# Layer norm of a cross-attention kernel: centering on ScalarE, rstd and gamma in one DVE pass

**Profile.** How to read it: one execution, slowest core, us unless ns; L and a number is a source line. 1 busy time by engine, 2 the same in 40 slices (tenths; PEclk the granted TensorE clock), 3 DMA queues, 4 the chain that set the end, 5 groups by cost and what they waited for, 6 DMA issues and landing times.

```text
span 667.5 us, 14800 instructions
## 1 busy us (share of the span) xinstructions
PE 628.5 (94%) x5217; PEld 427.1 (64%) x5217; DVE 475.5 (71%) x680; ACT 342.8 (51%) x657; POOL 479.2 (72%) x458
## 2 busy tenths in 40 slices
PE   9989999998999988999899999999899998998893
PEld 7756676666666655766666666666567665664452
DVE  4677778668687665776777776775867766666875
ACT  5524556544656444564565553654465644545470
POOL 9302686858988587685898769785896858787882
PEclk9999999999999988999999998999999998998998
DMA  8377634461365413553135532666036521321010
GB/s 304 107 200 147 145 80 83 124 138 39 92 160 125 104 26 94 135 139 86 28 96 154 142 60 77 135 113 149 11 96 153 96 55 31 96 77 36 1 57 27
DMA packets 96016, 67.04 MB, mean 100 GB/s; under 512 B 69892, under 2 KB 82192, under 8 KB 95952
## 3 DMA queue, kind: packets, MB, share of 16 engines
q1 hardware_dynamic: 95952, 66.16, 40.4%
HBM read 24.52 MB, written 3.67 MB: 42 GB/s over the span
## 4 chain that ended last, share of the span: by engine, by line
PE 75%; DVE 12%; POOL 8%; issue 4%; ACT 0%; POOLq 0%; DVEq 0%
PE ps_task L593 33%; PE ps_task L644 11%; PE ps_scores L604 10%; PE ps_scoresT L628 9%; DVE top L903 4%; PE ps_task L552 4%; POOL pair_sums L1013 3%; PE ps_scores L593 2%; PE ps_task L670 2%; POOL head_sums L1018 2%; DVE y L871 1%; DVE attn_sums L910 1%; DVE y L887 1%; DVE stats L874 1%; POOL head_sums L1021 1%
## 5 line engine op out<-in xcount | busy, mean ns | idle before, releaser
L791 ACT ACTIVATE probsT<-ps_scoresT 125x448 f32<-125x448 f32 x384 | 204.2, 545 | 226.0 <-PE ps_scoresT L628 223.5
L903 DVE TENSOR_REDUCE top<-ps_scores 112x1 f32<-112x750 f32 x256 | 235.8, 928 | 109.9 <-PE ps_scores L604 108.3
L1013 POOL TENSOR_TENSOR pair_sums<-probsT 125x672 f32<-125x672 f32 x122 | 203.2, 1666 | 137.4 <-ACT probsT L791 127.7
L628 PE MATMUL ps_scoresT<-stacks 100*125 100x224 f16 x768 | 135.9, 262 | 0.8 <-ACT probsT L791 0.4
L593 PE MATMUL ps_task<-wvT,ctxT 128*125 128x512 f16 x564 | 135.2, 379 | 0.9 <-DVE parts L859 0.9
L604 PE MATMUL ps_scores<-stacks 96*112 96x512 f16 (+1 forms) x512 | 127.0, 330 | 7.4 <-DVE top L903 4.7
L593 PE MATMUL ps_task<-ctxT,wkT 128*128 128x375 f16 x708 | 132.4, 326 | 0.1
L628 PEld LDWEIGHTS ps_scoresT<-stacks 100*125 100x125 f16 x768 | 94.8, 138 | 40.0 <-ACT probsT L791 4.9
L644 PE MATMUL ps_task<-probsT,v 125*32 125x224 f32 x1488 | 86.9, 379 | 15.0 <-DVE parts L859 14.6
L1018 POOL TENSOR_TENSOR head_sums<-pair_sums 125x224 f32<-125x224 f32 x122 | 93.0, 763 | 10.4
L593 PEld LDWEIGHTS ps_task<-wvT,ctxT 128*125 128x125 f16 x564 | 73.1, 136 | 33.4 <-DVE parts L859 1.1
(11 more groups left out here) (100 smaller groups left out, 526.4 us busy)
## 6 DMA issues: line engine op xcount, KB each, us to landing
stacks<-parts SPq DMA_DIRECT2D x256, 60.9 KB, 2.0
ctx_in<-in_ctx SPq DMA_DIRECT2D x8, 768.0 KB, 5.5
stacks<-parts SPq DMA_DIRECT2D x128, 46.9 KB, 2.0
resid<-in_x SPq DMA_DIRECT2D x8, 448.0 KB, 3.7
ctx_in<-in_ctx SPq DMA_DIRECT2D x7, 512.0 KB
out_y<-y SPq DMA_DIRECT2D x16, 224.0 KB, 2.5
x_in<-in_x SPq DMA_DIRECT2D x8, 256.0 KB, 3.2
stacks<-parts SPq DMA_DIRECT2D x128, 14.0 KB, 1.8
```

Of the source, the lines that this page charges most:

```text
L628: last = nc.tensor.matmul(ps_scoresT[0:KP, piece % 2, NQ * i:NQ * i + NQ], stacks[:, g, h, KP * k:KP * k + KP], stacks[:, g, h, Qc], start ...
L791: nc.scalar.activation(probsT[0:KP, g % 2, h, 2 * j:2 * j + 2, :].rearrange("p k q -> p (k q)"), ps_scoresT[0:KP, piece % 2, 0:2 * NQ], AC ...
L903: nc.vector.tensor_reduce(top[0:QP, g % 2, HG * q + h:HG * q + h + 1], ps_scores[0:QP, s % RING, 0:NK], AX.X, ALU.max).then_inc(top_ready, 1)
L1013: nc.gpsimd.tensor_tensor(pair_sums[0:KP], probsT[0:KP, g % 2, h, 0:3, :], probsT[0:KP, g % 2, h, 3:6, :], ALU.add).then_inc(pair_sums_rea ...
```

**Old kernel.**

| what | value |
|---|---|
| median of three runs | 668.23 us (667.76 to 674.51) |
| profiled execution, its own time | 669.29 us |
| its span | 667.5 us |
| TensorE matmul busy | 628.5 us, 94% |
| DVE busy | 475.5 us, 71% |
| ScalarE busy | 342.8 us, 51% |
| GpSimd busy | 479.2 us, 72% |
| mean granted TensorE clock | 0.978 |

**Task.**

```python
q = (queries @ Wq.T + bq).reshape(B, Nq, HEADS, D_K).transpose(0, 2, 1, 3)
k = (keys @ Wk.T + bk).reshape(B, Nk, HEADS, D_K).transpose(0, 2, 1, 3)
v = (values @ Wv.T + bv).reshape(B, Nk, HEADS, D_K).transpose(0, 2, 1, 3)
att = jax.nn.softmax(jnp.einsum('bhqd,bhkd->bhqk', q, k) / np.sqrt(D_K), axis=-1)
out = jnp.einsum('bhqk,bhkd->bhqd', att, v)
out = out.transpose(0, 2, 1, 3).reshape(B, Nq, HEADS * D_K) @ Wo.T + bo
out = queries + out
mean = jnp.mean(out, axis=-1, keepdims=True)
var = jnp.var(out, axis=-1, keepdims=True)
out = (out - mean) / jnp.sqrt(var + 1e-05) * gamma + beta
```

**Change tried.** ScalarE computes mean - y (an Identity activation with scale -1 and the mean as bias) in steps 21 and 23. GpSimd turns the sign of the gamma row once at the start. DVE multiplies by rstd and by the turned gamma in one pass in steps 26 and 29. GpSimd computes rstd as before and adds beta one step later; in the ninth iteration DVE adds beta for both halves. The store of a half waits accordingly.

```diff
-    LN_STEP = 3 * UNIT
+    GAMMA_STEPS = (3 * UNIT + 2, 3 * UNIT + 5)
...
                 def store_half(q):
-                    if q == 1 and isinstance(b, int) and b == B:
-                        sp.wait_ge(last_ready, 1)
+                    if isinstance(b, int) and b == B:
+                        sp.wait_ge(last_ready, q + 1)
                     else:
                         sp.wait_ge(y_ready, 2 * (b - 1) + q + 1)
                     store(b - 1, q)
...
+            def center(q, batch):
+
+                act.wait_ge(mean_ready, 2 * batch + q + 1)
+                nc.scalar.activation(y[0:QP, q], y[0:QP, q], ACT.Identity, bias=mean_var[0:QP, q, 0:1],
+                                     scale=-1.0).then_inc(centered, 1)
...
+                    if has_output(b) and s - 3 in O_STEPS:
+                        center(O_STEPS.index(s - 3), b - 1)
...
-            def center(q, batch):
+            def times_gamma(q, batch):
+
+                dve.wait_ge(centered, 2 * batch + q + 1)
                 dve.wait_ge(rstd_ready, 2 * batch + q + 1)
-                nc.vector.tensor_scalar(y[0:QP, q], y[0:QP, q], mean_var[0:QP, q, 0:1], rstd[0:QP, q:q + 1],
-                                        ALU.subtract, ALU.mult).then_inc(centered, 1)
-
-            def gamma_beta(q, batch):
-
-                dve.wait_ge(centered, 2 * batch + q + 1)
-                nc.vector.tensor_tensor(y[0:QP, q], y[0:QP, q], rows["gamma"][0:QP], ALU.mult).then_inc(last_scaled, 1)
-                dve.wait_ge(last_scaled, 1)
+                nc.vector.scalar_tensor_tensor(y[0:QP, q], y[0:QP, q], rstd[0:QP, q:q + 1], rows["gamma"][0:QP],
+                                               ALU.mult, ALU.mult).then_inc(y_scaled, 1)
+
+            def last_beta(q, batch):
+                dve.wait_ge(y_scaled, 2 * batch + q + 1)
                 nc.vector.tensor_tensor(y[0:QP, q], y[0:QP, q], rows["beta"][0:QP], ALU.add).then_inc(last_ready, 1)
...
-                    last = isinstance(b, int) and b == B
-                    wait_for_rstd = 4 if last else 3
-                    if has_output(b) and s - wait_for_rstd in O_STEPS:
-                        center(O_STEPS.index(s - wait_for_rstd), b - 1)
-                        if last and s - wait_for_rstd == O_STEPS[1]:
-                            dve.wait_ge(rows_loaded, 3 * DMA)
-                            gamma_beta(1, b - 1)
+                    if has_output(b) and s in GAMMA_STEPS:
+                        dve.wait_ge(gamma_turned, 1)
+                        times_gamma(GAMMA_STEPS.index(s), b - 1)
+                        if isinstance(b, int) and b == B:
+                            last_beta(GAMMA_STEPS.index(s), b - 1)
...
-            def times_gamma(q, batch):
-                pool.wait_ge(centered, 2 * batch + q + 1)
-                nc.gpsimd.tensor_tensor(y[0:QP, q], y[0:QP, q], rows["gamma"][0:QP], ALU.mult).then_inc(y_scaled, 1)
-
...
             pool.wait_ge(rows_loaded, 3 * DMA)
+            nc.gpsimd.tensor_scalar(rows["gamma"][0:QP], rows["gamma"][0:QP], -1.0, None, ALU.mult).then_inc(gamma_turned, 1)
...
-                        last = isinstance(b, int) and b == B
-                        for q in range(1 if last else 2):
-                            at = O_STEPS[1] + 3 if last else LN_STEP + 2 * q
-                            if s == at:
-                                times_gamma(q, b - 1)
-                            if s == at + 1:
+                        for q in range(2):
+                            if s == GAMMA_STEPS[q] + 1 and not (isinstance(b, int) and b == B):
                                 plus_beta(q, b - 1)
```

More of the change, by code:

```diff
@@ L276, in build @@
         recip_ready, attn_scaled, attn_low_saved = sem("recip_ready"), sem("attn_scaled"), sem("attn_low_saved")
-        last_sums_ready, last_scaled, last_ready = sem("last_sums_ready"), sem("last_scaled"), sem("last_ready")
+        last_sums_ready, last_ready = sem("last_sums_ready"), sem("last_ready")
         stats_ready, mean_ready, centered, bias_ready = sem("stats_ready"), sem("mean_ready"), sem("centered"), sem("bias_ready")
@@ L283, in build @@
         const_ready, resid_ready, var_eps_ready, rstd_ready = sem("const_ready"), sem("resid_ready"), sem("var_eps_ready"), sem("rstd_ready")
+        gamma_turned = sem("gamma_turned")
         y_scaled, y_ready = sem("y_scaled"), sem("y_ready")
```

**Outcome.** New time over old: 0.9668, so faster.

The changed kernel takes 647.21 us (median of four runs, 646.54 to 648.40) against 668.0 us for the kernel before, measured beside it. The ratio is 0.9668, with a 95% interval of 0.9608 to 0.9728. The profiled execution has a span of 646.5 us, 21.0 us less than before, and a mean granted TensorE clock of 0.987 instead of 0.978; its own time, 648.40 us, is the longest of the four.

A forecast was written before the change was run, and what follows sets the result against it. The prediction took TensorE, 94% busy, to bound the kernel. From 668.2 us it subtracted 12.4 us for the waits for the save of K and 2.0 us for the tail, giving 653.8 us, range 649 to 662.

The forecast's parts named there:

- The price of a wait: TensorE's six waits for DVE's save of K, 14.6 us in all; 85% counted as gained, 12.4 us.
- the prediction's 2.7 us for every place: Both centerings, 0.89 and 1.82 us, leave DVE's queue ahead of the save of K: 2.7 us.
- The sum: Whole kernel: 668.2 - 12.4 - 2.0 = 653.8 us.
- the wait term: TensorE's six waits for the save of K: 14.6 x 0.85 = 12.4 us gained.
- the tail term: DVE's passes after the second mean end near 662.6 instead of 664.81 us: 2.2 us less, 2.0 counted.
- The place that the prediction looked at: One timeline of a wait for the save of K, which starts at 324.75 us after 2.43 us of idle time.
- four DVE passes back to back: In the tail, four passes of about 0.69 us follow the second mean at 659.80 us, ending near 662.6 us.
- The way to a slower kernel: ScalarE waiting for the mean delays exponentials, the later second-half store holds up stack DMAs: 681 us; slower by over 1%: 0.03.

**Why the prediction was too cautious.**

The prediction was 653.8 us with a range from 649 to 662; the kernel took 647.21 us. The direction and the place of the gain were right. The price of a wait was not: the gain was 20.8 us where 668.2 - 653.8 = 14.4 were forecast.

1. **The main cause of the gain: DVE's queue ahead of one save.** TensorE needs a K task saved by DVE before its attention matmuls of step 25. In the kernel before, two centerings stood in DVE's order ahead of that save, and TensorE sat idle 2.4 us in each of six batches, 14.6 us in all. The centerings took 0.89 and 1.82 us in four of the six; in the other two 0.88 and 0.87 us, while another DVE pass that stays ahead of the save took 1.46 us instead of 0.43, so that the prediction's 2.7 us for every place was read from one place and too much for two. The prediction counted on 85% of the 14.6 us, 12.4 us. The waits fell to 1.7 us, a gain of 12.9 us; those 1.7 us are in the two places with the slow other pass. With DVE's centering alone moved from steps 21 and 23 to steps 26 and 29, still on DVE, and GpSimd's gamma and beta behind it, the kernel took 647.97 us, against 669.54 us for the kernel before beside it: the whole gain within the scatter. With four unused DVE passes put into steps 21 and 23 of the changed kernel, where 2.7 us of centering had been, it took 666.02 us.

2. **The step that failed: the price of a wait was taken to be its idle time.** The sum held the 14.6 us and no term for the clock. Behind four of the six waits the granted clock fell to a mean of 0.58 to 0.62 over the stretch (0.50 at first, then 1.00 again), and the 48 attention matmuls took 3.90 to 4.16 us instead of 2.48 us: 6.4 us more. With that term the forecast would have been 653.8 - 6.4 = 647.4 us, and that this meets the 647.21 us to 0.2 us is luck in part, as the wait term was 0.5 us too small and the tail term 0.4 us too large. That it was idle time that did it was shown by filling it: with 20 unused matmuls in each wait, all six stretches took 2.48 us, and the way from the first to the sixth of them was 6.4 us shorter, although the save came as late as before. That kernel took 665.6 us against 669.54 us, 3.9 us less, with an interval from 1.9 to 6.9 us; its last batch and tail ran at a lower clock in the profiled run and took 6.9 us longer, so the 6.4 us are shown by the trace and not by the median. The Trainium skill, "TensorE: Matmul & The Clock Gate", Part 1, says that a gate sets TensorE's clock to one of two levels by how busy the engine has lately been; the trace agrees at four of the six places, with the granted clock at 1.00 ahead of the wait and at 0.50 right behind it at the fourth; at the first and third it stayed at 1.00 behind a wait as long.

3. **The sign was there to be read before the change.** The attention matmuls of the kernel before had a mean of 379 ns and a median of 353 ns; after the change the median is still 353 ns and the mean 357 ns. The place that the prediction looked at was one of the two where the clock stayed at 1.00 (2.48 us for the 48 matmuls), so a single place did not show it.

4. **The tail: the passes as expected, a little slower.** The prediction counted 2.0 us; from the end of the second mean to DVE's last pass the traces show 1.6 us. How much of it reached the kernel's time no run shows: from the sixth attention to the end it was 104.9 us before, 103.5 us in the changed kernel, and 102.6 us with the centering alone moved and the old tail. It expected four DVE passes back to back. But GpSimd computes the second rstd beside them, and its two small operations took 0.66 and 1.01 us instead of 0.40 and 0.55 us, so DVE waited 0.55 us for rstd between its passes. The Trainium skill, "GPSIMD Engine Reference", Specifications, says that GpSimd shares its SBUF interfaces with VectorE and contends with DVE instructions that have two SBUF inputs or run in a performance mode with two ports. The trace agrees: the two small operations took longer beside DVE passes with two SBUF inputs. DVE was slowed too, with one SBUF tensor: in the tail before, its centering took 0.52 us without a large GpSimd pass beside it and 1.47 us with one; whether it uses two ports no row shows.

5. **The way to a slower kernel did not open.** ScalarE's centering took 0.71 us where 0.6 us was estimated. In the batches with a batch ahead it did not hold up TensorE: the waits for exponentials stayed at 0.4 us. The store of the second half, which now becomes ready three steps later, left no DMA wait on TensorE in the list of its waits.

**What to carry to other kernels.**

Ask what stands in the queue ahead of the instruction that another engine waits for: here the same DVE work, five and six steps later, was worth 21.6 us, and handing part of it to other engines added nothing that these runs can tell. When a wait of TensorE is priced, look at all its places in the trace and at the granted clock of the stretch behind each, not at one place; here 14.6 us of idle time cost 21 us. A group of equal matmuls whose mean lies above what most single ones take can be the sign for it.

**What the runs showed of the hardware that was not expected.**

- In the kernel before, with waits of 2.42 to 2.44 us, the clock fell behind the second, fourth, fifth and sixth, and not behind the first and third. With four unused DVE passes in the changed kernel it fell at the same places: behind the second and fourth of four waits of 2.26 us, and behind both waits of 3.19 us. Behind 1.42 us and less it stayed at 1.00 in every place looked at. What sets the first and third place apart was not settled.
- DVE's pass of rstd and gamma (112x512, two SBUF tensors) took 0.74 us for the first half of the queries in the six batches, and 1.14 to 1.18 us for the second half there and in the iteration behind them, where GpSimd's sums run beside nearly all of it. The centering with one SBUF tensor had ranged from 0.52 to 1.83 us.
- In the last batch and the tail, the same code took 6.9 us longer in one profiled run (with the unused matmuls in earlier batches) than in that of the kernel before: TensorE was busy 7.3 us more there, at a clock of 0.50 in one stretch of 10 us where the other had 0.92. That is more than the tail's whole gain.
